# Additive attention scores: where the key is added, how tanh is taken, and which engine sums the chunks

**Profile.** The page is one execution under the profiler, slowest core; times in us unless marked ns, Lnnn a source line. Parts: engine busy times, 40 slices in busy tenths (PEclk is TensorE's granted clock), DMA queues, the critical chain, the costliest instruction groups (busy, mean ns, idle before and its releaser), DMA issues.

```text
span 1344.4 us, 20733 instructions
## 1 busy us (share of the span) xinstructions
PE 1205.8 (90%) x5429; PEld 874.7 (65%) x5430; DVE 829.3 (62%) x1651; ACT 598.8 (45%) x977; POOL 131.6 (10%) x222
## 2 busy tenths in 40 slices
PE   6898989898988591499999999999999999999995
PEld 5664252543415120388888888888888888888894
DVE  5926978787786694355655644576544454476864
ACT  2143978776785591233333222334232222234441
POOL 0000120312303303100100100010100010010101
PEclk9988999898897695599999999999999999999998
DMA  9810010101101103242432521262412241154330
GB/s 318 308 43 33 0 63 0 63 23 40 63 0 63 59 0 124 79 143 94 139 124 94 166 62 62 64 209 95 160 62 64 92 149 62 62 176 125 131 127 21
DMA packets 79432, 126.44 MB, mean 94 GB/s; under 512 B 7691, under 2 KB 40587, under 8 KB 79399
## 3 DMA queue, kind: packets, MB, share of 16 engines
q1 hardware_dynamic: 68358, 99.92, 22.6%
q0 software_dynamic: 8336, 26.01, 5.2%
q10 hardware_dynamic: 2704, 0.10, 0.2%
HBM read 91.62 MB, written 37.90 MB: 96 GB/s over the span
## 4 chain that ended last, share of the span: by engine, by line
PE 75%; ACT 7%; issue 6%; DVE 5%; DMA 3%; POOL 1%; ACTq 1%; DVEq 1%; POOLq 0%; SPq 0%
PE PS L1268 28%; PE PS L1300 25%; PE PS L1116 7%; ACT h_ring L556 6%; PE PS L1211 3%; PE PS L1098 2%; PE PS L1209 2%; DMA xin<-dispatched 2%; PE PS L1193 2%; PE PS L1256 2%; PE PS L1153 1%; PE PS L1086 1%; DVE partial L848 1%; PE PS L1134 1%; DMA ctx_sb<-in_ctx_dram 1%
## 5 line engine op out<-in xcount | busy, mean ns | idle before, releaser
L611 ACT ACTIVATE relu_out<-PS,b1T 128x512 f32<-128x512 f32 (+1 forms) x256 | 123.7, 526 | 465.7 <-PE PS L1268 399.6
L556 ACT ACTIVATE h_ring<-featT,txtT 128x512 f32<-128x512 f32 x400 | 247.5, 708 | 22.6 <-PE PS L1211 22.4
L987 DVE CAST hh<-relu_out 128x512 fp32r<-128x512 f32 (+1 forms) x192 | 74.0, 386 | 283.5 <-ACT relu_out L611 283.5
L1268 PE MATMUL PS<-xh,w1h 128*128 (+2 forms) x704 | 242.7, 345 | 6.7 <-DVE xl L1004 2.9
L1268 PE MATMUL PS<-xh,w1l 128*128 (+2 forms) x704 | 243.3, 346 | 0.0
L1268 PE MATMUL PS<-xl,w1h 128*128 (+2 forms) x704 | 242.9, 345 | 0.0
L1300 PE MATMUL PS<-w2h,hh 128*128 128x512 f32 x512 | 206.7, 404 | 0.0
L1300 PE MATMUL PS<-w2h,hl 128*128 128x512 f32 x512 | 200.4, 391 | 0.0
L1300 PE MATMUL PS<-w2l,hh 128*128 128x512 f32 x512 | 200.3, 391 | 0.0
L1268 PEld LDWEIGHTS PS<-xh,w1h 128*128 128x128 f32 x704 | 133.8, 190 | 24.5 <-issue 9.9
L1268 PEld LDWEIGHTS PS<-xl,w1h 128*128 128x128 f32 x704 | 133.8, 190 | 14.3
(11 more groups left out here) (191 smaller groups left out, 1386.7 us busy)
## 6 DMA issues: line engine op xcount, KB each, us to landing
w1s<-in_L_ffn_w_dram SPq DMA_DIRECT2D x64, 512.0 KB, 4.3
w2s<-in_L_ffn_w_dram SPq DMA_DIRECT2D x64, 512.0 KB, 3.7
dispatched<-blank POOLq DMA_DIRECT2D x1, 10320.0 KB, 32.5
xin<-dispatched SPq DMA_DIRECT2D x8, 1290.0 KB, 7.7
x_all<-in_x_dram SPq DMA_DIRECT2D x8, 1024.0 KB, 16.2
out_dram<-pay SPq DMA_DIRECT2D x8, 1024.0 KB, 5.0
b2wide<-in_L_ffn_b_dram SPq DMA_DIRECT2D x8, 256.0 KB, 7.9
ctx_sb<-in_ctx_dram SPq DMA_DIRECT2D x1, 1232.0 KB
```

The source lines that it names most:

```text
L556: ins = act.activation(h_ring[:, t, c, :], featT[k][:, c, :], ACT.Tanh, bias=txtT[:, c, ds(bb, 1), ds(g * G + t, 1)].rearrange("p b t -> p ...
L611: ins = act.activation(relu_out[:, f, cols], src, ACT.Relu, bias=b1T[:, ds(j * QF + f, 1)])
L987: dve.tensor_copy(high, src).then_inc(s_hh, 1)
L1268: ins = pe.matmul(dst, wt[k][:, c, f * P:(f + 1) * P], xt[:, ds(e % 2, 1), c, a:z].rearrange("p k n -> p (k n)"), start=(c == 0 and m == 0 ...
```

**Old kernel.**

| what | us |
|---|---|
| median of 3 runs | 1348.13 |
| lowest, highest | 1344.62, 1354.41 |
| span of the profiled execution | 1344.4 |
| TensorE busy (share of the span) | 1205.8 (90%) |
| VectorE busy | 829.3 (62%) |
| ScalarE busy | 598.8 (45%) |

**Reference program.**

```python
txt_proj = jnp.einsum('btd,de->bte', textual_features, Ws)
feat_proj = jnp.einsum('bfd,de->bfe', features, W)
h = jnp.tanh(txt_proj[:, None, :, :] + feat_proj[:, :, None, :] + b[None, None, :, :][..., 0, :])
rho = jnp.einsum('bftd,d->bft', h, w[:, 0])
qm = q_masks.astype(jnp.float32)
rho = rho + (1.0 - qm)[:, None, :] * NEG
att = jax.nn.softmax(rho, axis=-1)
```

**Patch.** VectorE adds the key to the features, chunk by chunk, into `h_ring`; ScalarE takes one tanh over the four chunks of a key in place, without a bias. TensorE sums all four chunks, each with its own weight columns in `wsel`; even chunks go to four partitions of the bank from 0 on, odd ones to four from 32 on (two column groups of the array). Both lie in one bank, which all groups of keys share. VectorE copies 36 partitions of it, now after the adds of the last key of a group, and `fold` (two identity blocks) adds the two halves when the rows are turned. The evacuation of the next batch's features stands behind the groups instead of ahead of them. The memory of `partial` stays reserved under another name.

```diff
-        bankR = PS[0:G, 2:4, :]
+        bankR = [PS[q * HALF:q * HALF + G, 3, :] for q in (0, 1)]
+        bankR_all = PS[0:HALF + G, 3, :]
...
             def batch(bb, ib, k, last):
                 n = act.value_load(ctl[0:1, 0, ds(bb, 1)], min_val=1, max_val=NG)
                 k0 = act.value_load(ctl[0:1, 1, ds(bb, 1)], min_val=0, max_val=B * NG)
-                wait_apart(act, s_afree, 2 * DC * (bb + 1))
                 with act.Fori(0, n) as g:
                     for t in range(G):
-                        wait_apart(act, s_hfree, (k0 + g) * G + t + 1)
-                        for c in range(DC):
-                            ins = act.activation(h_ring[:, t, c, :], featT[k][:, c, :], ACT.Tanh,
-                                                 bias=txtT[:, c, ds(bb, 1), ds(g * G + t, 1)].rearrange("p b t -> p (b t)"))
-                        ins.then_inc(s_h, 1)
+                        wait_apart(act, s_sum, (k0 + g) * G + t + 1)
+                        act.activation(h_ring[:, t, :, :], h_ring[:, t, :, :], ACT.Tanh).then_inc(s_h, 1)
...
             def groups(bb, k, next_features):
-                if next_features:
-                    for c in range(DC - 1):
-                        evac_f(bb + 1, 1 - k, c)
                 n = dve.value_load(ctl[0:1, 0, ds(bb, 1)], min_val=1, max_val=NG)
                 k0 = dve.value_load(ctl[0:1, 1, ds(bb, 1)], min_val=0, max_val=B * NG)
-                if next_features:
-                    evac_f(bb + 1, 1 - k, DC - 1)
+                wait_apart(dve, s_afree, 2 * DC * (bb + 1))
                 with dve.Fori(0, n) as g:
                     kk = k0 + g
                     for t in range(G):
-                        dve.wait_ge(s_h, kk * G + t + 1)
-                        dve.wait_ge(s_hfree, kk * G + t + 3)
-                        chain = Chain(s_gch, kk * 2 * G + 2 * t)
-                        part = partial[:, t % 2, :]
-                        chain.link(dve.tensor_scalar(part, h_ring[:, t, 1, :], w_col[:, 1:2], None, ALU.mult))
-                        chain.link(dve.scalar_tensor_tensor(part, h_ring[:, t, 2, :], w_col[:, 2:3], part,
-                                                            ALU.mult, ALU.add))
-                        dve.scalar_tensor_tensor(part, h_ring[:, t, 3, :], w_col[:, 3:4], part,
-                                                 ALU.mult, ALU.add).then_inc(s_sum, 1)
-                        if t == 0:
+                        wait_apart(dve, s_hfree, kk * G + t + 1)
+                        for c in range(DC):
+                            ins = dve.tensor_scalar(h_ring[:, t, c, :], featT[k][:, c, :],
+                                                    txtT[:, c, ds(bb, 1), ds(g * G + t, 1)].rearrange("p b t -> p (b t)"),
+                                                    None, ALU.add)
+                        ins.then_inc(s_sum, 1)
+                        if t == G - 1:
                             rows(kk + bb, kk)
+                if next_features:
+                    for c in range(DC):
+                        evac_f(bb + 1, 1 - k, c)
                 rows(k0 + n + bb, k0 + n)
                 dve.wait_ge(s_row, k0 + n + bb + 2)
...
                 dve.wait_ge(s_hfree, kk * G + G)
                 dve.wait_ge(s_row, copy + 1)
-                dve.tensor_copy(rho_rows[:, :], bankR[:, ds((kk + 1) % 2, 1), :].rearrange("p a f -> p (a f)"))\
+                dve.tensor_copy(rho_rows[:, :], bankR_all)\
                    .then_inc(s_rfree, 1)
...
-                                    ident[0:G, 0:G], start=True, stop=True)
+                                    fold[:, :], start=True, stop=True)
...
                     kk = k0 + g
-                    pe.wait_ge(s_rfree, kk + bb + 1)
-                    bk = bankR[:, ds(kk % 2, 1), :].rearrange("p a f -> p (a f)")
+                    wait_apart(pe, s_rfree, kk + bb + 2)
                     for t in range(G):
...
                         wait_apart(pe, s_h, kk * G + t + 1)
-                        pe.matmul(bk, wsel[:, t, :], h_ring[:, t, 0, :], start=(t == 0), stop=False)
-                        wait_apart(pe, s_sum, kk * G + t + 1)
-                        pe.matmul(bk, onesel[:, t, :], partial[:, t % 2, :], start=False,
-                                  stop=(t == G - 1)).then_inc(s_hfree, 1)
+                        for c in range(DC):
+                            ins = pe.matmul(bankR[c % 2], wsel[:, c, t, :], h_ring[:, t, c, :],
+                                            start=(t == 0 and c < 2), stop=(t == G - 1 and c > 1))
+                        ins.then_inc(s_hfree, 1)
                         if t == 0:
                             tokens_first(kk + bb, g)
```

More of the change, by code:

```diff
@@ L28, in xattn_moe_kernel @@
     G = 4
+    HALF = 32
     NG = -(-T // G)
@@ L66, in xattn_moe_kernel @@
         onesel = sb("onesel", [P, G, G])
-        wsel = sb("wsel", [P, G, G])
+        fold = sb("fold", [HALF + G, G])
+        wsel = sb("wsel", [P, DC, G, G])
         w_col = sb("w_col", [P, DC])
@@ L140, in xattn_moe_kernel @@
         h_ring = part(attention, "h_ring", [P, G, DC, S])
-        partial = part(attention, "partial", [P, 2, S])
-        rho_rows = part(attention, "rho_rows", [G, S])
+        part(attention, "apart_from_prelude", [P, 2, S])
+        rho_rows = part(attention, "rho_rows", [HALF + G, S])
         z = part(attention, "z", [P, NI, T])
@@ L216, in xattn_moe_kernel @@
         s_h = sem("tanh_ready")
-        s_sum = sem("partial_ready")
-        s_gch = sem("partial_chain")
+        s_sum = sem("tanh_argument_ready")
         s_hfree = sem("rho_key_done")
@@ L379, in _ @@
             pool.memset(onesel[:, :, :], 0.0).then_inc(s_const, 1)
+            pool.memset(fold[:, :], 0.0).then_inc(s_const, 1)
             pool.memset(txtT[:, :, :, T:TP], 0.0).then_inc(s_const, 1)
@@ L395, in _ @@
                       allow_small_or_imprecise_dtypes=True).then_inc(s_const, 1)
-            pool.wait_ge(s_const, 13)
+            pool.wait_ge(s_const, 14)
             pool.affine_select(out=ident[:, :], in_=ident[:, :], compare_op=ALU.not_equal, fill=1.0,
@@ L403, in _ @@
                                base=0, pattern=[[1, G], [-1, G]], channel_multiplier=0).then_inc(s_const, 1)
+            pool.affine_select(out=fold[:, :], in_=fold[:, :], compare_op=ALU.not_equal, fill=1.0,
+                               base=0, pattern=[[-1, G]], channel_multiplier=1).then_inc(s_const, 1)
+            pool.wait_ge(s_const, 18)
+            pool.affine_select(out=fold[:, :], in_=fold[:, :], compare_op=ALU.not_equal, fill=1.0,
+                               base=-HALF, pattern=[[-1, G]], channel_multiplier=1).then_inc(s_const, 1)
             pool.memset(blank[:, PAY - 1:PAY], BIG).then_inc(s_const, 1)
@@ L408, in _ @@
             pool.sem_inc(s_yfree, 1)
-            pool.wait_ge(s_const, 17)
+            pool.wait_ge(s_const, 20)
             pool.wait_ge(s_ldw, 9 * 16)
@@ L695, in _ @@
             dve.wait_ge(s_mask, 16)
-            dve.wait_ge(s_const, 17)
+            dve.wait_ge(s_const, 20)
             pre.link(dve.tensor_copy(maskf[:, :], mask_i[:, :]))
-            dve.memset(PS[0:G, 3, :], 0.0)
+            dve.memset(bankR_all, 0.0)
             pre.link(dve.tensor_scalar(active[:, :], maskf[:, :], 0.0, None, ALU.is_gt))
@@ L800, in _ @@
                     dve.tensor_scalar(wc_wide[:, m, c, :], ones[:, :], wc_col[:, m, c:c + 1], None, ALU.mult)
-            dve.tensor_scalar(wsel[:, :, :], onesel[:, :, :], w_col[:, 0:1], None, ALU.mult).then_inc(s_wide, 1)
+            for c in range(DC):
+                ins = dve.tensor_scalar(wsel[:, c, :, :], onesel[:, :, :], w_col[:, c:c + 1], None, ALU.mult)
+            ins.then_inc(s_wide, 1)
             moments(pre, list(range(2, B - 2)))
@@ L1073, in _ @@
         def _(pe):
-            pe.wait_ge(s_const, 17)
+            pe.wait_ge(s_const, 20)
             pe.wait_ge(s_pre, 2)
```

**Predicted.** It took a serial loop through the single sum bank (last add, copy, TensorE's matmuls) as the bound: 75 us from steps plus 30 us from batches' starts, 105 us more, giving 1455 us, range 1390 to 1545 us.

**Effect.** The edit cost 8.6% of the run time.

The changed kernel takes 1460.88 us in the median of four runs (1456.63 to 1463.35), against 1346.38 us for the kernel before in its four runs. The ratio is 1.0858, with a 95% interval of 1.0811 to 1.0906: slower by 8 to 9%. The profiled executions differ by as much, 1461.3 us against 1344.4 us of span, 116.9 us.

A forecast was written before the change was run, and what follows sets the result against it.

The forecast's parts named there:

- The pace of the engines: In the key loop, TensorE's four full-precision matmuls a key overlap in pairs: 1.7 us a key, or 3.4 at half clock.
- The pause: At each group's start TensorE has stood still for some 3 us, held by the copy of the group before.
- The clock behind the pause: After such a pause TensorE runs one matmul at full clock, then 6 us at half, with transposes taking 1.87 us.
- The term of the steps: From group to group the loop closes at about 14.3 us against 9.9: 17 groups times 4.4 gives 75 us.
- The term of the starts: Each batch's first group waits for four adds and a copy, about 4 us later in each of 8 batches: 30 us.
- The sum of 105 us: Predicted loss over the eight batches: 75 us from the steps between groups plus 30 us from the batches' starts.
- The way to no change: In the key loop, full clock and adds faster than the old products: loop 10 us, about 1350 us; chance within 1% 0.05.
- The price of some 1550 us: If TensorE's column groups do not overlap: 3.4 us a key even at full clock, a loop of 17.5 us.

**Why the prediction was right, and where two of its terms were off.**

The main cause of the slower time is the order of VectorE's copy in a loop that one bank of sums closes. TensorE may not begin a group before the copy of the group before it; VectorE made that copy after four adds, and the fourth of them waited for TensorE's last key of the group before: in the kernel after it begins 0.2 to 0.3 us behind that key in each of the 17 steps from one group to the next in a batch. With the copy moved up behind the first add, and nothing else changed, the kernel took 1362.1 us instead of 1460.88 us; with two banks and no such wait it took 1331.79 us, less than the kernel before (1350.32 us in the runs beside it).

- **The pace of the engines (held).** The prediction had four matmuls a key in two column groups overlap in pairs, 1.7 us a key at full clock. The trace shows 1.89 us for one key alone, 5.32 us for three in a row and 1.72 us from one key's start to the next one's. A single full-precision matmul, two instructions, starts 0.86 us before the next one in the trace before, so the four would take 3.4 us in a row; the groups do overlap. The Trainium skill, "TensorE: Matmul & The Clock Gate", section "Part 3: Packing small matmuls — row/col tiling", gives a speedup of 2.38 times for three column tiles. Here two groups give 3.4 / 1.72, about twice.
- **The pause (held).** It predicted that TensorE stands still for some 3 us at each group's start; 17 waits took 49.6 us, 2.9 us each.
- **The clock behind the pause (held in kind).** It predicted half clock for some 6 us after each pause. Of the 17 groups behind such a pause, 15 show it in part: key 0 takes 2.3 to 3.6 us instead of 1.89, and in some the transposes take 1.87 us instead of 1.05. Two groups run at the full clock throughout, and their steps are 11.04 and 11.05 us from first key to first key. Kept busy with useless matmuls in the pauses, TensorE had a granted clock of 0.97 instead of 0.83 between 200 and 300 us, and the kernel took 50 us less.
- **The term of the steps (too large).** It had 14.3 us a step against 9.9 us, 75 us over 17 steps. Measured are 12.87 against 9.56 us, 56 us. The named pieces of the 14.3 us add up to 13.65 us. Six steps did take 14.2 to 14.4 us from first key to first key; nine took 12.6 to 13.1 us and two 11.04 and 11.05 us, as less of them ran at half clock. So the step after was over-sized because half clock was put behind every pause at its full length, and because four adds take 1.7 us (5.11 us for three keys' adds) and not 1.95 us. The step before was over-sized as well. It was read late in a batch, where ScalarE sets the pace, and put down to ScalarE throughout; earlier in a batch tanh lies ready, and in six of the 17 steps, 8.3 to 8.5 us long, VectorE works without a pause on its product and two sums, 1.97 us a key, and sets the pace. The chain of waits of the kernel before shows it (start us, us, what):

```profile
271.73 0.76 DVE partial L848
273.70 0.76 DVE partial L848
275.67 0.77 DVE partial L848
277.65 0.76 DVE partial L848
```

- **The term of the starts (too small).** It had about 4 us for each of eight starts, 30 us in all, for the wait on four adds and a copy; measured are 58 us. That wait came out: in the second batch, for one, the four matmuls of the first key begin 10.3 us after the counting matmuls, where before the second matmul of the first key, the one that waits for VectorE, began 6.4 us after them. What the sum had at nothing is the first key itself. After a pause of 6 to 11 us on TensorE its four matmuls take 3.4 to 3.6 us, and the transposes stand behind them; before, a single matmul of 0.95 to 1.8 us was left there. That is some 19 us over the eight starts. It also left out two starts at which VectorE's first add comes 3.3 and 4.0 us later than at the others, some 7 us: there the loop over pairs of batches turns back. With the copy moved up behind the first add the eight starts still took 88 us against 60.6 us before. No run put the moved evacuation back alone, so its share in that is not shown.

The sum of 105 us thus met the 117 us of the two spans in part by luck, through errors that offset each other: 19 us too many in the steps, 28 us too few in the starts, and 4 us at the batches' ends that the prediction left out. The way to no change that it named, adds fast enough and a full clock with a loop of 10 us, did not come: the adds were faster, but even at full clock the loop needs 11.04 us a step. The price of some 1550 us that it put on column groups without overlap does not follow from its own terms: 17 steps of 17.5 us instead of 9.9 and 30 us for the starts give about 1507 us.

**What to carry to other kernels.**

When engines are chained round a ring of buffers, walk the loop in program order: a copy that frees a buffer should stand behind what it needs and ahead of work that waits on its consumer. Busy shares fell on all three engines here while the time rose, so what counts is the length of the loop, not the work in it. In this loop the pauses of some 3 us on TensorE cost twice, once as the pause and once more in the clock behind it: filled with useless matmuls, they left some 60 us of the loss, and 50 us were the clock. Behind the pauses of 1.2 us that were left with the copy moved up, all 17 groups ran at the full clock.

**What the runs showed of the hardware that was not expected.**

In the kernel after, two register loads and the entry into a loop of run-time length keep VectorE waiting some 1.9 us ahead of a batch's first add, as nothing else stands there for it to do. In the kernel before the same loads ran while VectorE evacuated features; only ahead of its last batch, where nothing is evacuated, did VectorE wait there, 2.2 us. At two batches, where the loop over pairs of batches turns back, the wait is 5.9 and 5.2 us. The chain of waits of the kernel after shows the second of them (start us, us, what; a q behind an engine's name is its sequencer):

```profile
368.53 0.09 DVE counts_in L944
368.61 3.16 issue
371.77 0.09 DVEq L950
371.89 0.32 DVEq L840
372.24 0.21 DVEq L840
...
373.95 0.09 DVE h_ring L848
```

The register loads (L840 and the line behind it) come only after 3.16 us in which nothing is seen. The kernels with the copy moved up, with two banks and with the pauses filled show waits of 5.3 to 5.9 us as their longest here too, so the pattern does not hang on the place of the copy. In the kernel before, VectorE went on 0.3 us after it branched back at the same two turns.

The Trainium skill, "Runtime: NRT & Kernel Launch", section "Instruction fetch mechanics", says that a taken branch to code outside the current window has to fetch it by DMA first. The trace agrees: between the branch and VectorE's next instruction the DMA queue for instructions moves two packets of 8 KB, at both turns of the kernel after, while the kernel before moves none at its turns. The profile does not name the engine that they are for, and no run removes the fetch alone, so it stays the likely cause and not a shown one.
